# Attention with transposed scores: the causal mask of the row maxima moves from TensorE to DVE, and the second pair of maxima products is spread around the second group of scores

## The chip, the cores and the metric

The kernel runs on one core of a Trainium2 chip. The metric is the device time of one execution in microseconds (us). Five engines work from queues of their own and meet at semaphores: PE (TensorE, matrix products), DVE (VectorE), ACT (ScalarE), POOL (GpSimd) and SP, which here only issues DMAs.

## The reference, cut to what matters

Two layers are computed. The change lies in the attention of the second layer, on 2 samples of 2048 tokens with 16 heads of 16 channels:

```python
q = proj(wq, bq)
k = proj(wk, bk)
v = proj(wv, bv)
scores = jnp.einsum('bhqd,bhkd->bhqk', q, k) * scale
mask = jnp.triu(jnp.full((t, t), NEG, jnp.float32), k=1)
attn = jax.nn.softmax(scores + mask, axis=-1)
out = jnp.einsum('bhqk,bhkd->bhqd', attn, v)
```

## The kernel before

The function `phase_attention` works in 8 groups of 4 heads (4 groups per sample). Queries and keys are cut into 4 chunks `c` of 512 tokens (`CH`), each of 4 tiles of 128. Each group is handled twice: first the row maxima of its scores are found, and 22 turns later (`LAG`) the transposed scores are computed with the maxima as extra rows of the product, put through exp, and multiplied with the values. One turn of PE's loop `for j in range(NS)` serves both: the maxima of step `MSTEPS[j]` for the newer group, and the scores of the step 22 behind. A group has 40 turns. Groups 1 to 7 do both jobs in all turns; group 0 has no scores in its first 22 turns.

**A turn on PE, in program order.** The pair of maxima products for head pair 0 (`maxima(..., 0)`, two matmuls of 48 rows on the two halves of the array, L1352, into two of the three PSUM buffers of `MX`); the transposed scores of head pair 0 and then of pair 1 (`scores_t`, four matmuls each, L1379, into the four banks of `ST`); the pair of maxima products for head pair 1; the product with the values of the step before (`pv`, eight matmuls, L1399); and in some turns one more job that takes a buffer of the same ring of three: `turn_max` (L1410, turns 1, 17, 29, 37) or `turn_out` (L1418, turns 11, 19, 23, 39). A matmul of `scores_t` waits (L1377) until ACT has read its bank.

**The ring.** Each maxima product waits for `mx_free`, so product k waits until DVE has read product k-3. DVE takes the maximum of each with one `tensor_reduce` (L1486). After `turn_max` it copies the row of maxima (L1491), after `turn_out` it divides the output (L1501, L1503), and after the last step of a chunk it reduces the maxima (L1521).

**The masks.** The maxima steps of a chunk begin on the diagonal: turns 0 to 3, 16 to 19, 28 to 31 and 36 to 39. There a product is only 128, 256, 384 and 512 columns wide, and its last 128 columns are masked by adding `above`, a triangle of -1e30, through PE: `pick` (an identity) times `above2`, two matmuls of 64 rows per product (L1360), eight a turn. Before that, the two triangles `above` and `below` and the identity are built by POOL and cut into halves by DMA in `phase_ffn_qkv` (semaphore `halves_in`). The scores have their own diagonal, masked in the same way with `below2` (L1387): turns 6 to 9, 14 to 21 and 34 to 37, of 512, 384, 256 and 128 columns.

**ACT.** It applies exp to the four banks of `ST` in the order written (L1473). In turns 10, 18, 22 and 38, after the third of the four, it also copies the finished output `O` out of PSUM (`act_out`, L1460).

Of the kernel before, what the change touches and what calls it, by code (L numbers as in the profile page):

```python
# [15 lines left out]
P = 128  # L16
# [792 lines left out]
def phase_ffn_qkv(kit, S, early):  # L809
# [8 lines left out]
    with Room(nc, "fq") as r:  # L818
# [15 lines left out]
        above, below = piece[:, 2, 3, 0:P], piece[:, 2, 3, P:2 * P]  # L834
# [37 lines left out]
        with nc.Block() as block:  # L872
            @block.sync
            def _(sp):
                early.issue(sp)
                sp.wait_ge(masks, 2)
                sp.wait_ge(S["identb_ready"], 1)
                for whole, split in zip((above, below, S["identb"]), S["halves"]):
# [237 lines left out]
            def _(pool):  # L1116
                pool.memset(above, 0.0)
                pool.drain()
                pool.memset(below, 0.0)
                pool.drain()  # L1120
                pool.affine_select(out=above, in_=above, compare_op=ALU.is_ge, fill=NEG, base=0,
                                   pattern=[[-1, P]], channel_multiplier=1).then_inc(masks, 1)
# [14 lines left out]
            def _(dve):  # L1137
# [59 lines left out]
                for t in range(LAST):  # L1197
# [16 lines left out]
                    if live(t - 4):  # L1214
                        for m in range(2):
                            half = slice(2 * m, 2 * m + 2)
                            if t == 4 and m == 0:
                                dve.wait_ge(halves_in, 192)
                            dve.wait_ge(p2_ready, 2 * (t - 4) + m + 1)
                            dve.tensor_tensor(piece[:, 2, half], full_qk[:, half], piece[:, 1, half], ALU.subtract).then_inc(p3_ready, 1)  # L1220
# [8 lines left out]
def phase_attention(kit, S):  # L1229
# [20 lines left out]
    N2 = 2 * B  # L1250
    AT = (NS * GH + NC) % 3
    with Room(nc, "att") as r:
# [4 lines left out]
        above2, below2, pick = S["halves"]  # L1257
# [18 lines left out]
        ov_done, o_ready, tr_done = r.sem("ov_done"), r.sem("o_ready"), r.sem("tr_done")  # L1276
        vg_ready, vg_free, steps, consts = r.sem("vg_ready"), r.sem("vg_free"), r.sem("steps"), r.sem("consts")
# [60 lines left out]
        def pe_group(pe, mxg, old, first=False):  # L1338
# [3 lines left out]
            def maxima(c, n, p):  # L1342
                rr, w = n % CT, c - n // CT
                cols = (rr + 1) * P if w == c else CH
                if p == 0 and rr == 0 and c == NC - 1:
                    pe.wait_ge(in_q[mxg[1]][w], LOADS)
                    pe.sem_inc(in_q[mxg[1]][w], -LOADS)
                for half in range(2):
                    k = slice(64 * half, 64 * half + MAIN)
                    pe.wait_ge(mx_free, 1)  # L1350
                    pe.sem_inc(mx_free, -1)  # L1351
                    mm = pe.matmul(MX[:, (u[0] + half) % 3, 0:cols], Q[k, 0, mxg[1], c, p, rr * P:(rr + 1) * P],  # L1352
                                   K[k, 0, mxg[1], w, p, 0:cols], start=True, stop=(w < c))
                    if w < c:
                        mm.then_inc(mx_done, 1)
                if w == c:
                    for part in range(2):
                        for half in range(2):
                            k = slice(64 * half, 64 * half + 64)
                            mm = pe.matmul(MX[:, (u[0] + half) % 3, rr * P:(rr + 1) * P], pick[k, part], above2[k, part],  # L1360
                                           start=False, stop=(part == 1))
                            if part == 1:
                                mm.then_inc(mx_done, 1)
                u[0] += 2

            def scores_t(eg, e, p):
# [6 lines left out]
                for part in range(2):  # L1373
                    for half in range(2):
# [8 lines left out]
                if diag:  # L1383
                    for part in range(2):
                        for half in range(2):
# [79 lines left out]
        def act_group(act, first=False):  # L1465

            for e, (c, n) in enumerate(ESTEPS):
                r0 = (n - CT * c) * P if n >= CT * c else 0
                for p in range(2):
                    for half in range(2):  # L1470
# [3 lines left out]
                        if e == HEADS_AT[c] and (p, half) == (1, 0) and not (first and e == 0):  # L1474
                            act_out(act, (c + 1) % NC)

        def dve_group(dve, mxg, old, first=False):
            ch = Chain(dve, steps)

            def maxima(c, n, p, half):  # L1480
# [5 lines left out]
                return dve.tensor_reduce(mx[:, c % 2, half, p, rr, w:w + 1], MX[:, (u[0] - 1) % 3, 0:cols], AX.X, ALU.max)  # L1486
# [70 lines left out]
        with nc.Block() as block:  # L1557
# [27 lines left out]
            def _(pool):  # L1585
                pool.memset(Vg[:], 1.0)
# [1144 lines left out]
def two_layers(nc, ins, out_d):  # L2731
    with ExitStack() as ctx:
# [20 lines left out]
        S["halves"] = [sb(name, [P, 2, P], BF16) for name in ("above2", "below2", "pick")]  # L2753
# [103 lines left out]
```

## Time and profile before

| what | value |
|---|---|
| median of 3 runs | 2660.43 us (2653.91 to 2663.92) |
| the profiled execution | 2659.1 us |
| its span, from the first to the last instruction | 2657.4 us |
| outside the span | 1.7 us |
| granted TensorE clock, mean | 0.932 |
| attention, from the first maxima product to the last | 993.3 to 1896.9 us of the span |

The span is what instructions of the core cover; the profiled execution's own time is slightly longer. Durations are from that one execution. The attention of 8 groups is a third of the span. A row of a timeline is: start, duration of the merged run, engine, line, operation, written tile <- read tiles, shapes, count, and in brackets the idle time of the engine before it with what ended it. "PEld" is the weight load of a matmul; "DVEq" or "PEq" means that the wait ended in the engine's own sequencer.

### The profile page before, as it was taken

The numbers are of one execution on the slowest core, as the hardware profiler recorded it, in microseconds if no ns is written. First come the engines' busy times: TensorE is split into PE (matmuls) and PEld (weight loads), VectorE is DVE, ScalarE is ACT, GpSimd is POOL, SyncE is SP. The second block draws the span as 40 slices with busy tenths as digits, with TensorE's granted clock in tenths as the row PEclk, the third lists the DMA queues.
The fourth block names the chain that finished last, engine by engine and source line by source line (L and its number), as shares of the span: only waits on it lengthen the run. The fifth ranks groups of instructions, "written<-read, shape, count | busy, mean of one in ns | idle before, by whom it ended". The sixth has DMA issues, their size and how long they took to land. (4 is left out here: it accounts for less than half of the span.)

```text
span 2657.4 us, 46806 instructions
## 1 busy us (share of the span) xinstructions
PE 2277.1 (86%) x14317; PEld 1233.3 (46%) x14317; DVE 1651.4 (62%) x3577; ACT 1355.8 (51%) x2999; POOL 254.4 (10%) x422
## 2 busy tenths in 40 slices
PE   4669999898999958999999999999964787888778
PEld 2335555564666632434343434434343455555545
DVE  5788887625334348888778878878446344463323
ACT  2345555434333321666657666666755455556445
POOL 1011110000000010000000000000034000007201
PEclk7789999999999975999999999999986899999889
DMA  3000000020011122110111101100001000000010
GB/s 104 8 24 16 17 8 9 8 72 22 1 48 36 36 86 69 36 38 26 29 33 29 37 18 35 28 25 2 2 33 32 1 9 9 8 15 28 17 32 9
DMA packets 82307, 72.80 MB, mean 27 GB/s; under 512 B 21542, under 2 KB 79455, under 8 KB 82054
## 3 DMA queue, kind: packets, MB, share of 16 engines
q1 hardware_dynamic: 76102, 66.00, 8.3%
q0 software_dynamic: 3648, 2.15, 0.4%
q8 instruction: 123, 2.02, 0.3%
q10 hardware_dynamic: 2304, 1.58, 0.2%
q14 instruction: 130, 1.06, 0.1%
HBM read 50.05 MB, written 25.79 MB: 29 GB/s over the span
## 5 line engine op out<-in xcount | busy, mean ns | idle before, releaser
L1486 DVE TENSOR_REDUCE att_mx<-att_MX 128x1 f32<-128x512 f32 (+3 forms) x1280 | 704.9, 604 | 138.3 <-DVEq L1484 111.1
L1473 ACT ACTIVATE att_Pr<-att_ST 128x512 f32<-128x512 f32 (+3 forms) x1280 | 581.2, 541 | 300.1 <-ACTq L1472 278.1
L1352 PE MATMUL att_MX<-att_K,att_Q 48*128 48x512 bf16 (+3 forms) x1280 | 347.4, 362 | 54.5 <-PEq L1351 44.5
L1379 PE MATMUL att_ST<-att_Q,att_K 51*128 51x512 bf16 (+7 forms) x2560 | 342.7, 349 | 10.4 <-PEq L1377 9.1
L1399 PE MATMUL att_OV<-att_Pr,att_Vg 128*32 128x512 f32 (+3 forms) x2560 | 302.9, 545 | 0.1
L1352 PEld LDWEIGHTS att_MX<-att_K,att_Q 48*128 48x128 bf16 x1280 | 100.1, 94 | 366.3 <-issue 348.6
L1379 PEld LDWEIGHTS att_ST<-att_Q,att_K 51*128 51x128 bf16 (+1 forms) x2560 | 142.2, 94 | 94.4 <-issue 47.3
L509 PE MATMUL mix_pF<-mix_xm,cmw_Wfk 128*128 128x512 f32 x256 | 121.7, 627 | 19.8 <-DVE mix_xm L744 10.0
L954 PE MATMUL fq_pF<-fq_fT,fq_w1T 128*128 128x512 f32 x256 | 112.3, 593 | 3.1 <-issue 1.6
L527 PE MATMUL mix_pO<-cmw_Wfv,mix_kf 128*128 128x256 f32 x512 | 112.1, 380 | 2.5 <-ACT mix_sg L580 2.5
L969 PE MATMUL fq_pO<-fq_w2T,fq_g 128*128 128x256 f32 x512 | 111.9, 379 | 1.5 <-DVE hT L1176 1.5
L969 PEld LDWEIGHTS fq_pO<-fq_w2T,fq_g 128*128 128x128 f32 x512 | 97.2, 190 | 18.0 <-issue 5.2
L527 PEld LDWEIGHTS mix_pO<-cmw_Wfv,mix_kf 128*128 128x128 f32 x512 | 96.7, 190 | 16.7 <-ACT mix_sg L580 3.4
L571 ACT ACTIVATE mix_kf<-mix_pF 128x512 f32<-128x512 f32 x64 | 37.5, 595 | 128.4 <-PE mix_pF L509 128.4
L488 PE MATMUL mix_pK<-hT,mix_Wb 128*128 128x512 f32 x192 | 100.8, 607 | 0.0
L1360 PE MATMUL att_MX<-above,pick 64*128 64x128 bf16 x1024 | 96.2, 224 | 0.0
L2166 ACT ACTIVATE lgt_Pr<-lgt_pS,lgt_mx 128x128 f32<-128x128 f32 x256 | 90.2, 379 | 6.6 <-ACTq L2164 6.6
L509 PEld LDWEIGHTS mix_pF<-mix_xm,cmw_Wfk 128*128 128x128 f32 x256 | 50.7, 201 | 84.2 <-issue 57.9
L2126 PE MATMUL lgt_pu<-lgt_xT,lgw_Wq 128*128 128x512 f32 x128 | 69.4, 694 | 17.3 <-PEq L2118 17.3
L1057 ACT ACTIVATE fq_g<-fq_pF,fqw_b 128x512 f32<-128x512 f32 x64 | 44.0, 687 | 75.8 <-PE fq_pF L954 75.8
L1387 PE MATMUL att_ST<-below,pick 64*128 64x128 bf16 x1024 | 82.5, 215 | 0.0
L1399 PEld LDWEIGHTS att_OV<-att_Pr,att_Vg 128*32 128x32 f32 x2560 | 50.6, 108 | 66.4 <-issue 53.0
(342 smaller groups left out, 3519.1 us busy)
## 6 DMA issues: line engine op xcount, KB each, us to landing
qk_pieces<-fq_piece SPq DMA_DIRECT2D x48, 256.0 KB, 3.0
att_Q<-qk_pieces SPq DMA_DIRECT2D x384, 32.0 KB, 1.8
att_K<-qk_pieces SPq DMA_DIRECT2D x336, 32.0 KB, 1.8
mix_xin<-in_x SPq DMA_DIRECT2D x8, 512.0 KB, 3.8
mix_xres<-in_x SPq DMA_DIRECT2D x8, 512.0 KB, 4.2
out<-x SPq DMA_DIRECT2D x8, 512.0 KB, 2.9
hT<-in_w SPq DMA_DIRECT2D x2, 1024.0 KB, 8.3
mod_wmod<-in_L_wmod SPq DMA_DIRECT2D x1, 1536.0 KB
```

What stands on the lines that cost most here:

```text
L488: mm = pe.matmul(pK[:, o], W[shift][n][:, q, o * P:(o + 1) * P], hT[:, s, q, 1 - shift:CH + 1 - shift], start=(q == shift == 0), stop=(q = ...
L509: mm = pe.matmul(pF[:, o % 2], Wfk[:, q, o * P:(o + 1) * P], xm[:, 0, q], start=(q == 0), stop=(q == KD - 1))
L527: mm = pe.matmul(pA[:, j], kf[:, q, j * P:(j + 1) * P], Wfv[:, q], start=(q == 0), stop=(q == KH - 1))
L954: mm = pe.matmul(out, w1T[:, q, o * P:(o + 1) * P], fT[:, q], start=(q == 0), stop=(q == KD - 1))
L969: mm = pe.matmul(pO[:, j], g[:, k % 2, q, j * P:(j + 1) * P], w2T[:, q], start=(q == 0), stop=(q == KH - 1))
L1352: mm = pe.matmul(MX[:, (u[0] + half) % 3, 0:cols], Q[k, 0, mxg[1], c, p, rr * P:(rr + 1) * P], K[k, 0, mxg[1], w, p, 0:cols], start=True, ...
L1360: mm = pe.matmul(MX[:, (u[0] + half) % 3, rr * P:(rr + 1) * P], pick[k, part], above2[k, part], start=False, stop=(part == 1))
L1379: mm = pe.matmul(ST[:, 2 * p + half, r0:], K[k, part, eg[1], n // CT, p, n % CT * P:(n % CT + 1) * P], Q[k, part, eg[1], c, p, r0:], start ...
L1399: mm = pe.matmul(OV[32 * h:32 * h + 32, r0:], Vg[:, eg[1], n, h], Pr[:, e % 2, h, r0:], start=(e == HEADS_AT[c]), stop=(e == ENDS[c]), til ...
L1473: act.activation(Pr[:, e % 2, 2 * half + p, r0:], ST[:, 2 * p + half, r0:], ACT.Exp).then_inc(p_ready, 1)
L1486: return dve.tensor_reduce(mx[:, c % 2, half, p, rr, w:w + 1], MX[:, (u[0] - 1) % 3, 0:cols], AX.X, ALU.max)
L2166: last = act.activation(Pr[:, w % 2, h], pS[:, w % 2, h], ACT.Exp, bias=mx[:, w % 2, h:h + 1], accum_out=den[:, w % 2, h:h + 1])
```

## The change

In `maxima` on PE the mask products go, and each call now issues one product (`half` 0 or 1), closed at once. The order of a turn becomes: both products of head pair 0, scores of head pair 0, one product of head pair 1 (half 0), scores of head pair 1, the other product of head pair 1 (half 1), values. The scores of head pair 1 run their halves in the order 1, 0, and ACT's exps follow. On the diagonal DVE uses one `tensor_tensor_reduce` in place of `tensor_reduce`: it adds to the product, in place in PSUM, the last columns of `above` (an fp32 tile of 512 columns, zero but for the triangle in its last 128) and takes the maximum. `above` is built by POOL at the start of the phase, and the preparation of its halves (4 of 12 DMAs) goes.

```diff
-        above, below = piece[:, 2, 3, 0:P], piece[:, 2, 3, P:2 * P]
+        below = piece[:, 2, 3, 0:P]
...
-                sp.wait_ge(halves_in, 192)
+                sp.wait_ge(halves_in, 128)
...
+    HALVES = (0, 1), (1, 0)
...
-            def maxima(c, n, p):
+            def maxima(c, n, p, half):
...
-                for half in range(2):
-                    k = slice(64 * half, 64 * half + MAIN)
-                    pe.wait_ge(mx_free, 1)
-                    pe.sem_inc(mx_free, -1)
-                    mm = pe.matmul(MX[:, (u[0] + half) % 3, 0:cols], Q[k, 0, mxg[1], c, p, rr * P:(rr + 1) * P],
-                                   K[k, 0, mxg[1], w, p, 0:cols], start=True, stop=(w < c))
-                    if w < c:
-                        mm.then_inc(mx_done, 1)
-                if w == c:
-                    for part in range(2):
-                        for half in range(2):
-                            k = slice(64 * half, 64 * half + 64)
-                            mm = pe.matmul(MX[:, (u[0] + half) % 3, rr * P:(rr + 1) * P], pick[k, part], above2[k, part],
-                                           start=False, stop=(part == 1))
-                            if part == 1:
-                                mm.then_inc(mx_done, 1)
-                u[0] += 2
+                k = slice(64 * half, 64 * half + MAIN)
+                pe.wait_ge(mx_free, 1)
+                pe.sem_inc(mx_free, -1)
+                pe.matmul(MX[:, u[0] % 3, 0:cols], Q[k, 0, mxg[1], c, p, rr * P:(rr + 1) * P],
+                          K[k, 0, mxg[1], w, p, 0:cols], start=True, stop=True).then_inc(mx_done, 1)
+                u[0] += 1
...
-                    for half in range(2):
+                    for half in HALVES[p]:
...
-                    maxima(*MSTEPS[j], 0)
+                    for half in range(2):
+                        maxima(*MSTEPS[j], 0, half)
...
-                    for p in range(2):
-                        scores_t(eg, e, p)
+                    scores_t(eg, e, 0)
                 if mxg is not None:
-                    maxima(*MSTEPS[j], 1)
+                    maxima(*MSTEPS[j], 1, 0)
+                if eg is not None:
+                    scores_t(eg, e, 1)
+                if mxg is not None:
+                    maxima(*MSTEPS[j], 1, 1)
...
-                        if e == HEADS_AT[c] and (p, half) == (1, 0) and not (first and e == 0):
+                        if e == HEADS_AT[c] and (p, half) == (1, 1) and not (first and e == 0):
...
-                return dve.tensor_reduce(mx[:, c % 2, half, p, rr, w:w + 1], MX[:, (u[0] - 1) % 3, 0:cols], AX.X, ALU.max)
+                best, part = mx[:, c % 2, half, p, rr, w:w + 1], MX[:, (u[0] - 1) % 3, 0:cols]
+                if w < c:
+                    return dve.tensor_reduce(best, part, AX.X, ALU.max)
+                return dve.tensor_tensor_reduce(part, part, above[:, CH - cols:], 1.0, 2 * NEG, ALU.add, ALU.max, best)
...
+                pool.memset(above[:], 0.0)
+                pool.drain()
+                pool.affine_select(out=above[:, CH - P:], in_=above[:, CH - P:], compare_op=ALU.is_ge, fill=NEG, base=0,
+                                   pattern=[[-1, P]], channel_multiplier=1).then_inc(above_ready, 1)
...
+                dve.wait_ge(above_ready, 1)
```

## Rows read from the trace of the kernel before

**Rows 1.** The page, its first line: the span and its instructions.

```profile
span 2657.4 us, 46806 instructions
```

**Rows 2.** Busy time by stretch: group 0 (engines, clock, DMA share, GB/s).

```profile
993.30:1101.30 108.00, 97.42 (x607) 31.38 (x607) 88.01 (x166) 36.28 (x74) 4.14 (x17) 0.69 0.23 62
```

**Rows 3.** Groups by line and shape: count, busy us, mean ns, idle before.

```profile
L1486 DVE TENSOR_REDUCE att_mx<-att_MX 128x1 f32<-128x512 f32 x896 | 559.8, 683 | 51.3 <-DVEq L1484 39.8 <-PE att_MX L1352 2.9 <-PE att_MX L1360 1.8
...
L1360 PE MATMUL att_MX<-above,pick 64*128 64x128 bf16 x1024 | 96.2, 224 | 0.0
...
L1486 DVE TENSOR_REDUCE att_mx<-att_MX 128x1 f32<-128x256 f32 x128 | 48.3, 419 | 35.8 <-DVEq L1484 31.8 <-PE att_MX L1360 4.0
```

**Rows 4.** Timeline of turn 13 of group 2, a turn off the diagonal.

```profile
1249.77 0.39 PE L1352 MATMUL att_MX<-att_K,att_Q 48*128 48x512 bf16 x2
...
1250.30 2.48 DVE L1486 TENSOR_REDUCE att_mx<-att_MX 128x1 f32<-128x512 f32 x4 [0.19 <-DVEq L1484]
...
1251.11 0.09 PEld L1352 LDWEIGHTS att_MX<-att_K,att_Q 48*128 48x128 bf16 x1 [0.36 <-issue]
...
1251.44 1.06 PE L1399 MATMUL att_OV<-att_Pr,att_Vg 128*32 128x512 f32 x8
...
1252.44 0.39 PE L1352 MATMUL att_MX<-att_K,att_Q 48*128 48x512 bf16 x2
```

**Rows 5.** Timeline of turn 31 of group 2: on the diagonal, 512 columns.

```profile
1300.72 0.39 PE L1352 MATMUL att_MX<-att_K,att_Q 48*128 48x512 bf16 x2
...
1301.37 2.71 DVE L1486 TENSOR_REDUCE att_mx<-att_MX 128x1 f32<-128x512 f32 x4 [0.45 <-DVEq L1484]
...
1302.62 1.07 PE L1399 MATMUL att_OV<-att_Pr,att_Vg 128*32 128x512 f32 x8
...
1303.62 0.39 PE L1352 MATMUL att_MX<-att_K,att_Q 48*128 48x512 bf16 x2
```

**Rows 6.** Timeline of turns 29 and 30 of group 2: 256 and 384 columns.

```profile
1295.18 0.28 PE L1352 MATMUL att_MX<-att_K,att_Q 48*128 48x256 bf16 x2
...
1297.78 0.34 PE L1352 MATMUL att_MX<-att_K,att_Q 48*128 48x384 bf16 x2
...
1298.66 1.02 DVE L1486 TENSOR_REDUCE att_mx<-att_MX 128x1 f32<-128x384 f32 x2 [0.44 <-DVEq L1484]
```

**Rows 7.** Timeline of turns 11, 18 and 19 of group 2: waits for ACT.

```profile
1244.06 0.59 PE L1379 MATMUL att_ST<-att_Q,att_K 51*128 51x512 bf16 x3 [0.22 <-PEq L1377]
...
1244.80 1.06 PE L1399 MATMUL att_OV<-att_Pr,att_Vg 128*32 128x512 f32 x8
...
1262.17 0.65 PE L1352 MATMUL att_MX<-att_K,att_Q 48*128 48x384 bf16 x2
...
1263.73 1.57 ACT L1473 ACTIVATE att_Pr<-att_ST 128x512 f32<-128x512 f32 x3 [2.20 <-ACTq L1472]
...
1266.43 0.48 PE L1379 MATMUL att_ST<-att_Q,att_K 51*128 51x384 bf16 x3 [0.21 <-PEq L1377]
...
1268.88 0.39 PE L1352 MATMUL att_MX<-att_K,att_Q 48*128 48x512 bf16 x2
```

**Rows 8.** Timeline of turn 12 of group 2, behind an output turn.

```profile
1247.86 0.37 PE L1352 MATMUL att_MX<-att_K,att_Q 48*128 48x512 bf16 x1 [0.21 <-PEq L1351]
1248.47 0.37 PE L1352 MATMUL att_MX<-att_K,att_Q 48*128 48x512 bf16 x1 [0.24 <-PEq L1351]
```

**Rows 9.** Line L1832, a `tensor_tensor_reduce` of a later phase: ns min/median/max.

```profile
L1832 DVE CUSTOM_DVE_ANT_0 rts_dump<-rts_h,rows x64: 412/421/877, 1971.0 to 2041.0; 128x256 f32<-128x256 f32 x64
L1832 DVE DVE_READ_ACCUMULATOR2_ANT rts_dots<- x64: 75/79/85, 1971.4 to 2041.4; 128x1 f32 x64
```

**Rows 10.** Timeline of the start of group 0, turns 0 to 4.

```profile
994.00 0.49 DVE L1486 TENSOR_REDUCE att_mx<-att_MX 128x1 f32<-128x128 f32 x2 [4.39 <-PE att_MX L1360]
...
1003.24 7.26 DVE L1486 TENSOR_REDUCE att_mx<-att_MX 128x1 f32<-128x512 f32 x12 [0.39 <-PE att_MX L1360]
```

**Rows 11.** Timeline of POOL at the start of the phase.

```profile
988.43 3.51 POOL L1586 MEMSET att_Vg<- 128x4096 f32 x1 [29.72 <-POOLq L58]
```

More of the change, by code:

```diff
@@ L875, in _ @@
                 early.issue(sp)
-                sp.wait_ge(masks, 2)
+                sp.wait_ge(masks, 1)
                 sp.wait_ge(S["identb_ready"], 1)
-                for whole, split in zip((above, below, S["identb"]), S["halves"]):
+                for whole, split in zip((below, S["identb"]), S["halves"]):
                     for half in range(2):
@@ L1116, in _ @@
             def _(pool):
-                pool.memset(above, 0.0)
-                pool.drain()
                 pool.memset(below, 0.0)
                 pool.drain()
-                pool.affine_select(out=above, in_=above, compare_op=ALU.is_ge, fill=NEG, base=0,
-                                   pattern=[[-1, P]], channel_multiplier=1).then_inc(masks, 1)
                 pool.affine_select(out=below, in_=below, compare_op=ALU.is_ge, fill=NEG, base=0,
@@ L1217, in _ @@
                             if t == 4 and m == 0:
-                                dve.wait_ge(halves_in, 192)
+                                dve.wait_ge(halves_in, 128)
                             dve.wait_ge(p2_ready, 2 * (t - 4) + m + 1)
@@ L1256, in phase_attention @@
         Pr = r.sb("Pr", [P, 2, GH, CH])
-        above2, below2, pick = S["halves"]
+        below2, pick = S["halves"]
+        above = r.sb("above", [P, CH])
         mx = r.sb("mx", [P, 2, 2, 2, CT, NC])
@@ L1276, in phase_attention @@
         ov_done, o_ready, tr_done = r.sem("ov_done"), r.sem("o_ready"), r.sem("tr_done")
+        above_ready = r.sem("above_ready")
         vg_ready, vg_free, steps, consts = r.sem("vg_ready"), r.sem("vg_free"), r.sem("steps"), r.sem("consts")
@@ L1338, in pe_group @@
         def pe_group(pe, mxg, old, first=False):
-            def maxima(c, n, p):
+            def maxima(c, n, p, half):
                 rr, w = n % CT, c - n // CT
                 cols = (rr + 1) * P if w == c else CH
-                if p == 0 and rr == 0 and c == NC - 1:
+                if p == half == rr == 0 and c == NC - 1:
                     pe.wait_ge(in_q[mxg[1]][w], LOADS)
                     pe.sem_inc(in_q[mxg[1]][w], -LOADS)
-                for half in range(2):
-                    k = slice(64 * half, 64 * half + MAIN)
-                    pe.wait_ge(mx_free, 1)
-                    pe.sem_inc(mx_free, -1)
-                    mm = pe.matmul(MX[:, (u[0] + half) % 3, 0:cols], Q[k, 0, mxg[1], c, p, rr * P:(rr + 1) * P],
-                                   K[k, 0, mxg[1], w, p, 0:cols], start=True, stop=(w < c))
-                    if w < c:
-                        mm.then_inc(mx_done, 1)
-                if w == c:
-                    for part in range(2):
-                        for half in range(2):
-                            k = slice(64 * half, 64 * half + 64)
-                            mm = pe.matmul(MX[:, (u[0] + half) % 3, rr * P:(rr + 1) * P], pick[k, part], above2[k, part],
-                                           start=False, stop=(part == 1))
-                            if part == 1:
-                                mm.then_inc(mx_done, 1)
-                u[0] += 2
+                k = slice(64 * half, 64 * half + MAIN)
[4 more added lines that the diff above has]
+                u[0] += 1
             def scores_t(eg, e, p):
@@ L1384, in scores_t @@
                     for part in range(2):
-                        for half in range(2):
+                        for half in HALVES[p]:
                             k = slice(64 * half, 64 * half + 64)
@@ L1469, in act_group @@
                 for p in range(2):
-                    for half in range(2):
+                    for half in HALVES[p]:
                         act.wait_ge(st_done, 1)
@@ L2752, in two_layers @@
         S["wmod1"] = whole[:, 2 * KH * D:2 * KH * D + KD * 6 * D].rearrange("p (k n) -> p k n", k=KD)
-        S["halves"] = [sb(name, [P, 2, P], BF16) for name in ("above2", "below2", "pick")]
+        S["halves"] = [sb(name, [P, 2, P], BF16) for name in ("below2", "pick")]
         S["raw_in"] = ctx.enter_context(nc.semaphore("raw_in"))
```

## The prediction, made before the changed kernel was run

> **What bounds the kernel now.** I read the page first. Its span is 2657.4 us [rows 1]; the change touches only the attention, so I went to its groups by time, then to the instructions by line and shape, and then, since neither PE nor DVE is idle for long there, to the timeline of single turns. The reader is to see what releases what within one turn, because the maxima and the scores share PE, and a ring of three buffers ties PE to DVE.
>
> A turn off the diagonal [rows 4] is a closed loop. The first pair of products is issued at 1249.77. DVE begins to read the first at 1250.30 (0.53 later) and needs 683 ns [rows 3], to 1250.98. That read frees the buffer of the fourth product, whose weights load at 1251.11 (0.13 later). The product with the values follows at 1251.44 (0.33), and the next turn's first pair, queued behind it, at 1252.44 (1.00). The sum is 0.53 + 0.68 + 0.13 + 0.33 + 1.00 = 2.67 us. DVE's four reads take 2.48 us and it then idles 0.19, waiting for PE. The third product is not in this loop, and neither are the scores, which end before 1251.11. So issuing the third product earlier gains nothing in such a turn: I put zero on 21 or so of the 40 turns of a group. If the loop did not cover it, a product would cost 0.2.
>
> **The masks on PE.** There are 1024 mask products [rows 3], 8 in each of 128 turns. In a diagonal turn of 512 columns [rows 5] the same loop reads 1300.72, 1301.37 (0.65), plus 0.68 and 0.13, 1302.62 (0.44), 1303.62 (1.00): 2.90 us. Against rows 4 that is 0.12 more ahead of DVE's first read and 0.11 more between the fourth product and the values. Both are masks, and both go: 0.23 a turn where PE or this loop sets the time, 0.11 where DVE's first read is late for a reason of its own.
>
> **The new DVE operation.** No row before shows it reading PSUM and writing PSUM with this pair of operations. The nearest is L1832, the same instruction kind on 256 fp32 columns from SBUF [rows 9]: 421 ns at the median and a second instruction, the accumulator read, of 79. The reduce of 256 columns that it replaces takes 419 [rows 3]. In a stream the second one overlaps the tail of the first, as successive reduces overlap too, so I take the throughput as equal and the end 0.02 later. Bounds: nothing at all below (it cannot be cheaper, it reads and writes more), and above, a second cycle per column: the rows of 256 and 512 columns lie 264 ns apart, so 264 more per 256 columns and 528 more per 512. L1832's longest, 877 ns, lies near that end, but it is the rare one of 64 and the median sits at 421, so I take the lower end plus 0.03 for a slower start after a wait.
>
> Here the pages speak against the change. The Trainium skill (Vector Engine (DVE) Microarchitecture Reference, section 7, Points that are easy to get wrong) says that an operation of this family with two non-bf16 sources in SBUF runs at half throughput, as no read port is left for the accumulator. L1832 has two fp32 sources in SBUF and does not show it at its median. By the rule, and carried over to a source in PSUM, the time would be that of the DVE rival below.
>
> **The sum, group by group.** For one of the 7 groups that do both jobs:
>
> - 512 columns, turns 3 and 31: 0.23 less 0.02 for the later end, 0.21 each, 0.42.
> - 256 columns, turns 1, 17, 29, 37: 2.60 us for turn 29 with its `turn_max` [rows 6]. All eight masks are on PE's path or the loop's; 0.21 each, 0.84.
> - 128 columns at turns 16, 28, 36, and 384 at turns 2 and 30: DVE's first read waits for DVE's own maxima work or for the copy of the row. Turn 30 starts at 1297.78, and DVE starts at 1298.66 after 0.44 idle in its own queue [rows 6]. Only the masks behind the fourth product count: 0.11 less 0.02, 0.09 each, 0.45.
> - Turns 18 with 19 and 38 with 39: two diagonal turns of 384 and 512 columns with ACT's fifth operation between them. Turns 18 and 19 take 6.71 us (1262.17 to 1268.88) [rows 7]. The pair of products in turn 18 stretches over 0.65 instead of 0.34 [rows 6, 7]: the second waits for DVE to read turn 17's last product, and the scores and exps (1263.73) wait behind it. With turn 17's last product issued earlier, that wait goes (0.31), and so do the masks ahead of the scores (0.12). The exps start some 0.45 earlier, and PE's wait for the fourth (1266.43) ends as much earlier. Behind that wait come now the rest of the scores, two products and four masks; then only one product, which saves 0.2. Together 0.65 a pair, 1.30.
> - Turns 11 and 23: the same wait for ACT off the diagonal. PE stands at 1244.06 and reaches the values at 1244.80 [rows 7]. The third product now moves into the shadow of the wait: 0.2 each, 0.40. This is the gain of the new order.
> - Turn 0: it follows an output turn, so the third product waits until DVE has divided the output, as in turn 12, where it comes only at 1247.86 after 0.21 idle [rows 8]. Four score products are queued behind it now. With 128 columns the fourth product would have been free sooner, so they show: a loss of 0.10.
> - Turns 12, 20 and 24: the fourth product comes 0.61 after the third (1248.47) [rows 8], because DVE has to read the first. Four scores on two halves of the array take about 0.44, which fits in. Zero; 0.4 each if that cover were gone.
> - Turns 6, 14, 34: scores of 512 columns with `below` masks. The halves are no longer balanced before the fourth product, and PE becomes the limit: 0.12, 0.12 and 0.04 lost, 0.28.
>
> That is 0.42 + 0.84 + 0.45 + 1.30 + 0.40 - 0.10 - 0.28 = 3.03 us, times 7 is 21.2.
>
> Group 0 runs at a granted clock of 0.69 [rows 2] and its first 22 turns have no scores, so the masks stand bare between PE and DVE. From DVE's first read at 994.00 to the third read of turn 3 at 1003.24 [rows 10] are 9.24 us, while the 14 reads need 4 x 0.21 (128 columns, rows 10), 4 x 0.34 (between its neighbours), 4 x 0.47 [rows 6] and 2 x 0.60 [rows 4] = 5.3. Some 3.9 go. Turns 16 to 19 also hold DVE's own maxima work, so I take 2.5 there. Its second half has the entries above from turn 23 on, 1.7. Together 8.1.
>
> The slower start of the new operation, 0.03 at 11 or so turns of 8 groups, gives 2.5 back. The sum is 21.2 + 8.1 - 2.5 = 27 us.
>
> Edits at no cost: POOL's building of `above` (512 columns at the rate of 4096 in 3.51 us is 0.44, from 988.43 on) [rows 11] ends long before DVE's first read at 994.00 [rows 10]. With the triangle behind it I estimate under 1 us, which is what it would cost uncovered. The wait for it stands once, ahead of everything on DVE. `Vg` is filled that much later and is not read before turn 22. Four DMAs fewer on SP's queue in the phase before stand behind a wait that is not at its end. The reversed halves on ACT leave its count and its place for `O` as they are.
>
> The profiled execution took 2659.1 us, 1.7 around its span: 2659.1 - 27 = 2632. The median of the runs lies 1.3 above it, so I say 2633.
>
> **The rivals.**
>
> - *The queue behind the third product* (13 in 100). In turns 0, 12, 20 and 24 the scores now stand behind a product that waits for DVE. For it: the wait in rows 8. Against it: the fourth product waits 0.61 anyway. If the scores' 0.44 showed in full in all four turns, 1.8 a group and 14 us would go: 2647, and with the exps late as well 2651, which is no change that can be told.
> - *DVE at two cycles a column* (7 in 100), the one on the other side. Four reads of 512 columns would take 4 x 1.13 = 4.5 us against a turn of 2.9, so turns 3, 19, 31 and 39 grow by 1.0 to 1.6, those of 384 columns by 0.5, and the shorter ones only lose their gain: 5 to 6 us a group, near 2705. It decides from about 0.2 us more per operation than the reduce.
> - *The clock* (6 in 100). PE does less. If the granted clock fell in a group or two from 1.0 as it does in group 0, a group would last some 20 us longer: 2665 to 2690. Nothing in the other groups speaks for it; their PE queue is as dense as before.
> - *The plain turns shorten too* (12 in 100): the fourth product comes out closer to the scores and the values start sooner. With 0.1 in each of some 20 turns of 7 groups, 14 us: 2618. Against it stands the loop of rows 4.
> - *My forecast* (62 in 100): 2622 to 2645.
>
> **How the numbers follow.** A measurement of this kernel tells about 0.5% (13 us) from no change. Faster: 0.62 + 0.12 = 0.74. Same: 0.14. Slower: 0.12. The range reaches from below the case of the plain turns, 2613, to 2650, and leaves out the two slow cases and part of the first rival.
>
> **What the next profile would show.** Turns off the diagonal stay at 2.67. Turns 3 and 31 come to about 2.69, turn 29 to about 2.39, turns 18 and 19 together to about 6.05. L1360 is gone; the new DVE instruction takes about 686 ns at 512 columns, with 79 for the accumulator read. Group 0 is 8 us shorter, the others 3. It would be wrong if that instruction took over 880 ns at 512 columns, if in turns 12 and 24 the values started more than 0.33 behind the fourth product, or if a group ran below a granted clock of 0.95.

## The result: 0.7% faster, in the direction forecast, with 19 us less attention where 27 were forecast

The median of the changed kernel is 2637.6 us (five runs, 2635.2 to 2642.6) against 2660.4 before (2652.2 to 2663.9): the ratio is 0.9927, interval 0.9912 to 0.9942. Timed again it came to 0.9931 (0.9917 to 0.9945). The forecast was 2633 with a range of 2613 to 2650: the time lies in the range, but 2633 would be a ratio of 0.990, which lies outside both intervals. The ratio of each experiment is to runs of the kernel before that were taken beside it; their medians are 2657.5 to 2658.7, so the first set, with 2660.4, makes the gain look 2 to 3 us larger than the others would. The profiled execution took 2642.56 us; its first line answers to [rows 1]:

```profile
span 2640.8 us, 45266 instructions
```

The attention, from the start of the first maxima product to the start of the last (993.3 to 1895.0 before, which is 1.9 earlier than the end given in the table of the kernel before), took 901.7 us before and 882.3 after, 19.4 less (19.7 in the second profile of the same kernel), where the forecast was 27. In the table a turn lasts from its first maxima product to that of the next turn; the numbers are medians over groups 1 to 7, in us; for the pairs of turns and for all 40 they are sums of such medians. E1 to E7 are the experiments below.

```
turn            before after |  E1    E2    E3    E4    E5    E6    E7
0   (128)        3.08  3.39  | 3.12  3.41  3.30  3.04  3.39  3.30  2.98
1   (256)        2.59  2.47  | 2.47  2.59  2.37  2.47  2.41  2.47  2.41
2   (384)        2.94  2.93  | 2.93  2.94  2.83  2.93  2.88  2.93  2.88
3   (512)        2.90  2.78  | 2.78  2.90  2.67  2.78  2.72  2.78  2.72
11  (ACT waits)  4.05  3.85  | 4.05  3.85  3.85  3.85  3.85  3.85  3.85
12               3.40  3.41  | 3.41  3.41  3.39  3.41  3.41  3.49  3.42
13  (plain)      2.67  2.67  | 2.67  2.67  2.67  2.67  2.67  2.78  2.67
16  (128)        2.21  2.21  | 2.21  2.23  2.21  2.21  2.15  2.36  2.15
17  (256)        2.17  2.04  | 2.04  2.16  2.04  2.04  1.98  2.04  1.98
18+19 (384+512)  6.70  6.33  | 6.48  6.43  6.32  6.33  6.22  6.32  6.21
31  (512)        2.90  2.78  | 2.78  2.90  2.78  2.78  2.72  2.78  2.72
34               2.75  2.83  | 2.83  2.75  2.75  2.91  2.83  2.85  2.91
38+39 (384+512)  6.48  6.05  | 6.25  6.17  6.05  6.05  5.94  6.05  5.95
all 40 turns   111.76 110.25 |110.68 111.24 109.78 110.00 109.46 112.87 109.13
group 0        108.0  101.1  |101.1  102.7  100.8  101.0  100.3  105.2  100.3
attention      901.7  882.3  |887.1  892.9  881.8  881.2  877.4  907.2  875.2
```

Turn 23 moves as 11, turns 29 and 37 as 17, turn 30 as 2. The same turn varies by 0.02 between profiles, but turn 34 takes anything from 2.75 to 3.03 from group to group, before (2.75 to 2.91) and after, so I read nothing from its median. The 1.9 us that the turns (10.6) and group 0 (6.9) leave of the 19.4 lie mostly at the two wraps of the loop that handles two groups at a time (group 2 to 3 and 4 to 5), turns 39, 0 and 1, which last longer than the medians in every kernel. In the changed kernel PE stands 2.70 us at the ring there (to 1321.41), and then the granted clock is 0.50 for 6.8 us (1322.3 to 1329.1, and again 1547.6 to 1554.4); the kernel before has two such stretches of the same length.

Three experiments have one such stretch more, which the kernel before and both profiles of the changed kernel lack: in E1, E2 and E5 the clock is 0.50 for 3.4 us from turn 23 of group 3 on, and that turn lasts 6.2, 5.8 and 6.4 us against 4.3 to 4.4 in the other two kernels. That puts 1.5 to 2 us into their bottom row; whether the edits bring it or it varies from run to run is not shown. (E5 gets 0.6 of it back, as its second stretch at a wrap is only 3.4 us long.) The medians are free of it.

Group 0, the row that answers to [rows 2] (stretch, its length, busy us by engine, granted clock, DMA share, GB/s). It is 6.9 us shorter at nearly the same clock, and in group 1 the clock is 1.00 in both. Of the 6.9, 5.6 lie in the first 22 turns, where the clock is 0.50 in both kernels, so that gain isn't a change of clock. Turn 24 is different: the clock rises to 1.00 there in both, but 2.4 us into the turn in the kernel before and 1.3 us into it in the changed kernel, and the turn is 0.53 shorter.

```profile
996.56:1097.66 101.10, 96.47 (x479) 26.84 (x480) 90.35 (x231) 36.49 (x74) 5.05 (x20) 0.71 0.25 65
```

Now the groups by line and shape of the changed kernel, which answer to [rows 3]: the reduce has not changed, and the new operation takes 724 ns where I had put 686. Its second instruction, the accumulator read, takes 141 and not 79.

```profile
L1480 DVE TENSOR_REDUCE att_mx<-att_MX 128x1 f32<-128x512 f32 x768 | 474.4, 682 | 25.7 <-DVEq L1476 24.5
...
L1481 DVE CUSTOM_DVE_ANT_0 att_MX<-att_MX,att_above 128x512 f32<-128x512 f32 x128 | 85.3, 724 | 6.4 <-DVEq L1476 6.3
...
L1481 DVE DVE_READ_ACCUMULATOR2_ANT att_mx<- 128x1 f32 x512 | 72.3, 141 | 0.0
L1481 DVE CUSTOM_DVE_ANT_0 att_MX<-att_MX,att_above 128x384 f32<-128x384 f32 x128 | 67.8, 590 | 15.0 <-DVEq L1476 15.0
...
L1481 DVE CUSTOM_DVE_ANT_0 att_MX<-att_MX,att_above 128x256 f32<-128x256 f32 x128 | 51.0, 455 | 24.3 <-DVEq L1476 24.3
```

The timeline of turn 31 of group 2, which answers to [rows 5]. From the first product to DVE's read it takes 0.57, from there to the weights of the fourth product 0.88, to the values 0.33 and to the next turn 1.00: 2.78. No step holds masks any more. What is new stands in the second step: the weights follow the *accumulator read* (its end at 1295.74) by 0.12, and that ends 0.06 behind the operation.

```profile
1294.41 0.39 PE L1350 MATMUL att_MX<-att_K,att_Q 48*128 48x512 bf16 x2
...
1294.98 0.70 DVE L1481 CUSTOM_DVE_ANT_0 att_MX<-att_MX,att_above 128x512 f32<-128x512 f32 x1 [0.42 <-DVEq L1476]
...
1295.60 0.14 DVE L1481 DVE_READ_ACCUMULATOR2_ANT att_mx<- 128x1 f32 x1
...
1295.86 0.09 PEld L1350 LDWEIGHTS att_MX<-att_K,att_Q 48*128 48x128 bf16 x1 [0.47 <-issue]
...
1296.19 1.06 PE L1387 MATMUL att_OV<-att_Pr,att_Vg 128*32 128x512 f32 x8
...
1297.19 0.39 PE L1350 MATMUL att_MX<-att_K,att_Q 48*128 48x512 bf16 x2
```

Turn 13, off the diagonal, answers to [rows 4]. The third product now starts at 1245.14, ahead of the second scores, and this gains nothing: 0.54, 0.81, 0.33 and 1.00 add up to the old 2.68.

```profile
1244.47 0.39 PE L1350 MATMUL att_MX<-att_K,att_Q 48*128 48x512 bf16 x2
...
1245.01 2.48 DVE L1480 TENSOR_REDUCE att_mx<-att_MX 128x1 f32<-128x512 f32 x4 [0.25 <-DVEq L1476]
...
1245.14 0.37 PE L1350 MATMUL att_MX<-att_K,att_Q 48*128 48x512 bf16 x1
...
1245.82 0.09 PEld L1350 LDWEIGHTS att_MX<-att_K,att_Q 48*128 48x128 bf16 x1 [0.37 <-issue]
...
1246.15 1.06 PE L1387 MATMUL att_OV<-att_Pr,att_Vg 128*32 128x512 f32 x8
...
1247.15 0.39 PE L1350 MATMUL att_MX<-att_K,att_Q 48*128 48x512 bf16 x2
```

Turns 11 and 18 answer to [rows 7]. Behind PE's wait for ACT (scores at 1238.81) only one product is left, and the values start 0.54 behind the scores instead of 0.74. In turn 18 the first pair still stretches over 0.53 (0.65 before), so the wait for turn 17's last read has shrunk and not gone.

```profile
1238.81 0.59 PE L1367 MATMUL att_ST<-att_Q,att_K 51*128 51x512 bf16 x3 [0.20 <-PEq L1365]
...
1239.04 0.38 PE L1350 MATMUL att_MX<-att_K,att_Q 48*128 48x512 bf16 x1
...
1239.35 1.06 PE L1387 MATMUL att_OV<-att_Pr,att_Vg 128*32 128x512 f32 x8
...
1256.77 0.53 PE L1350 MATMUL att_MX<-att_K,att_Q 48*128 48x384 bf16 x2
```

Turn 0 is the one that got longer. Before, all eight score products (1213.28 to 1214.46) run while DVE divides the output, and the values follow the fourth product's masks:

```profile
1213.28 1.18 PE L1379 MATMUL att_ST<-att_Q,att_K 51*128 51x512 bf16 x8
...
1215.04 1.06 PE L1399 MATMUL att_OV<-att_Pr,att_Vg 128*32 128x512 f32 x8
```

After, PE stands 0.75 at the third product (the line it waits at is L1349, the ring), and four of the scores come behind it. From the third product to the values are 0.82 (0.47 before, 1214.57 to 1215.04), and the scores fill them. The fourth product no longer waits for DVE there: it starts 0.41 behind the end of DVE's accumulator read (median of groups 1 to 7), where it starts 0.15 behind it in turns 1, 3, 16, 29 and 31:

```profile
1209.36 0.21 PE L1350 MATMUL att_MX<-att_K,att_Q 48*128 48x128 bf16 x1 [0.75 <-PEq L1349]
...
1209.51 0.74 PE L1367 MATMUL att_ST<-att_Q,att_K 51*128 51x512 bf16 x4
...
1210.18 1.06 PE L1387 MATMUL att_OV<-att_Pr,att_Vg 128*32 128x512 f32 x8
```

### The profile page after: what moved, and what is told of

The parts are those of the page before. It is cut to its first block and busy times, and to the rows that moved or that the text cites. A ratio compares the mean times of both kernels' runs of the same rounds, so it can differ in the third digit from the quotient of the medians.

```text
span 2640.8 us, 45266 instructions
## 1 busy us (share of the span) xinstructions
PE 2264.9 (86%) x13293; PEld 1203.8 (46%) x13293; DVE 1669.6 (63%) x4089; ACT 1360.7 (52%) x2999; POOL 250.9 (10%) x422
## 3 DMA queue, kind: packets, MB, share of 16 engines
q14 instruction: 132, 1.08, 0.1%
## 5 line engine op out<-in xcount | busy, mean ns | idle before, releaser
L1480 DVE TENSOR_REDUCE att_mx<-att_MX 128x1 f32<-128x512 f32 x768 | 474.4, 682 | 25.7 <-DVEq L1476 24.5
L1350 PE MATMUL att_MX<-att_K,att_Q 48*128 48x512 bf16 (+3 forms) x1280 | 375.2, 362 | 49.3 <-PEq L1349 45.7
L1367 PE MATMUL att_ST<-att_Q,att_K 51*128 51x512 bf16 (+7 forms) x2560 | 396.2, 349 | 12.9 <-PEq L1365 10.9
L1481 DVE CUSTOM_DVE_ANT_0 att_MX<-att_MX,att_above 128x384 f32<-128x384 f32 (+3 forms) x512 | 238.2, 520 | 60.8 <-DVEq L1476 53.6
L1367 PEld LDWEIGHTS att_ST<-att_Q,att_K 51*128 51x128 bf16 (+1 forms) x2560 | 149.9, 94 | 107.2 <-issue 54.6
L1375 PE MATMUL att_ST<-below,pick 64*128 64x128 bf16 x1024 | 89.4, 215 | 0.0
```

The costliest lines, as they stand in the source:

```text
L1350: pe.matmul(MX[:, u[0] % 3, 0:cols], Q[k, 0, mxg[1], c, p, rr * P:(rr + 1) * P], K[k, 0, mxg[1], w, p, 0:cols], start=True, stop=True).the ...
L1367: mm = pe.matmul(ST[:, 2 * p + half, r0:], K[k, part, eg[1], n // CT, p, n % CT * P:(n % CT + 1) * P], Q[k, part, eg[1], c, p, r0:], start ...
L1480: return dve.tensor_reduce(best, part, AX.X, ALU.max)
L1481: return dve.tensor_tensor_reduce(part, part, above[:, CH - cols:], 1.0, 2 * NEG, ALU.add, ALU.max, best)
```

## The experiments

**E1, the masks alone.** The order of products, scores and halves, and the place of ACT's copy of `O`, are those of before; the masks are on DVE. The edit is against the changed kernel.

```diff
-    HALVES = (0, 1), (1, 0)
+    HALVES = (0, 1), (0, 1)
...
-                    scores_t(eg, e, 0)
-                if mxg is not None:
-                    maxima(*MSTEPS[j], 1, 0)
-                if eg is not None:
-                    scores_t(eg, e, 1)
+                    for p in range(2):
+                        scores_t(eg, e, p)
                 if mxg is not None:
-                    maxima(*MSTEPS[j], 1, 1)
+                    for half in range(2):
+                        maxima(*MSTEPS[j], 1, half)
```

> The masks go to DVE as in the changed kernel, but the order of products, scores and halves is that of the kernel before. Theory (the masks carry the gain; the new order gives 0.2 us each in turns 11 and 23 and about 0.2 in turns 19 and 39, and costs 0.3 in turn 0): turns 3 and 31 stay at the changed kernel's 2.78, turn 29 at 2.47, turns 11 and 23 go back to 4.05, turn 0 goes back to about 3.05, turns 6 and 14 do not change. Together 0.4 to 0.6 us a group more than in the changed kernel, 3 to 5 us in all: about 2641 us, ratio to the kernel before 0.992 to 0.995. Rival (the new order carries the gain, since it frees the scores from DVE): the time goes most of the way back, to 2652 or more, and turns 3 and 31 to 2.85 or more.

Measured: 2640.4 us (2638.9 to 2648.9), ratio 0.9931 (0.9918 to 0.9945); the attention takes 887.1. The named turns came out within 0.07 of the theory. In turn 11 the two products stand behind the wait again:

```profile
1238.63 0.59 PE L1367 MATMUL att_ST<-att_Q,att_K 51*128 51x512 bf16 x3 [0.22 <-PEq L1365]
...
1238.86 0.57 PE L1350 MATMUL att_MX<-att_K,att_Q 48*128 48x512 bf16 x2
...
1239.37 1.06 PE L1387 MATMUL att_OV<-att_Pr,att_Vg 128*32 128x512 f32 x8
```

The values start 0.74 behind the scores, as before. So the masks carry 14.6 of the 19.4 us, and some 16 without the extra stretch at half clock. The order adds a net 0.43 us a full group: it gains in turns 11, 23, 18 with 19 and 38 with 39, and loses 0.27 in turn 0. The rival, by which it carries the gain, asked for 2652 us or more and 2.85 in turns 3 and 31; both are out.

**E2, the order alone.** The masks stay on PE; of the second pair each product is followed by its own masks (in the kernel before, both products stand ahead of the masks of both). The edit is against the kernel before; the reversed halves of the scores and of ACT are left out here.

```diff
-                for half in range(2):
+                for half in halves:
...
-                        for half in range(2):
+                        for half in halves:
...
+                    scores_t(eg, e, 0)
                 if mxg is not None:
-                    maxima(*MSTEPS[j], 1)
+                    maxima(*MSTEPS[j], 1, (0,))
+                if eg is not None:
+                    scores_t(eg, e, 1)
+                if mxg is not None:
+                    maxima(*MSTEPS[j], 1, (1,))
```

> The new order alone: the masks stay on PE, each group of masks right behind its products. Theory: turns 11 and 23 come to 3.85, turn 0 to about 3.4, turns 18 with 19 and 38 with 39 lose about 0.2 a pair, turns 3 and 31 stay within 0.05 of the 2.90 of the kernel before, group 0 loses nothing in its first 22 turns. Together 0.3 to 0.6 us a group less than before, 2 to 4 us in all: 2655 to 2658, ratio 0.998 to 1.000. Rival (the new order carries the gain): 2645 or less, ratio 0.995 or less, and group 0 is 5 us or more shorter.

Measured: 2648.0 us (2643.9 to 2650.7), ratio 0.9960 (0.9946 to 0.9973), over twice the gain of my theory. The turns of the full groups behave as it says (0.52 a group in the medians), but group 0 is 5.3 us shorter, which is what the rival had said of it. Of this, 3.7 us lie in its first 22 turns, where I expected nothing. No scores exist there, so only the splitting of the pair can do it. The other 1.6 lie in turns 23, 24 and 39; in turn 24 the whole turn runs at full clock, of which 2.4 us ran at half clock before. DVE before, in turn 2 of group 0, gets its reads by twos, with a wait ahead of each two, as in [rows 10]:

```profile
1001.56 1.29 DVE L1486 TENSOR_REDUCE att_mx<-att_MX 128x1 f32<-128x512 f32 x2 [0.53 <-PE att_MX L1360]
...
1003.24 0.69 DVE L1486 TENSOR_REDUCE att_mx<-att_MX 128x1 f32<-128x512 f32 x1 [0.39 <-PE att_MX L1360]
```

In E2 it gets three in a row:

```profile
1001.75 1.89 DVE L1490 TENSOR_REDUCE att_mx<-att_MX 128x1 f32<-128x512 f32 x3 [0.38 <-PE att_MX L1361]
```

Before, the third product was not finished until the masks behind the fourth had run, and the fourth waits in the ring for DVE. Splitting the pair opens this knot, and by the program's order taking the masks off PE opens it as well. That is why E1 (14.6 us) and E2 (8.8) together are more than the change (19.4): in the first 22 turns of group 0 each has most of the same gain (5.6 and 3.7, and 5.6 with both).

**E3, the price of the new operation.** In turns 1, 2 and 3 a plain `tensor_reduce` reads as many columns. It reads columns left of the triangle twice, so this kernel leaves the maxima of the triangle itself out.

```diff
+                if rr and c == 3:
+                    step = (0, 0, P // 2, P)[rr]
+                    twice = bass.AP(tensor=part.tensor, offset=part.offset, ap=[part.ap[0], [step, 2], [1, cols // 2]])
+                    return dve.tensor_reduce(best, twice, AX.XY, ALU.max)
```

> The changed kernel, but in turns 1, 2 and 3 of each group (the diagonal tiles of 256, 384 and 512 columns of the last chunk) DVE uses a plain tensor_reduce over as many columns; it reads columns left of the triangle twice, so the triangle's own maxima are left out of the computation there. Turns 17 to 19 and 29 to 31 keep the new operation and are the control. Theory (what is missing of my forecast in the diagonal turns lies in the new DVE operation, about 40 ns more in itself and a later release behind its accumulator read): turn 3 falls from 2.78 to 2.67 to 2.70, turn 1 from 2.47 to 2.35 to 2.40, turn 2 from 2.93 to 2.82 to 2.86, while turns 29, 30 and 31 stay at 2.47, 2.94 and 2.78. Rival (it lies in the order of the products, or in PE): turns 1, 2 and 3 stay within 0.03 of 2.47, 2.93 and 2.78.

Measured, in a single run of 2644.1 us, by which the time can't be compared: 2.37, 2.83 and 2.67 in turns 1, 2 and 3, and 2.47, 2.93 and 2.78 in the controls 29, 30 and 31. Turn 3:

```profile
1215.59 0.39 PE L1350 MATMUL att_MX<-att_K,att_Q 48*128 48x512 bf16 x2
...
1216.12 2.48 DVE L1484 TENSOR_REDUCE att_mx<-att_MX 128x1 f32<-128x512 f32 x4 [0.53 <-DVEq L1476]
...
1216.93 0.09 PEld L1350 LDWEIGHTS att_MX<-att_K,att_Q 48*128 48x128 bf16 x1 [0.37 <-issue]
```

The steps are 0.53 and 0.81 instead of 0.57 and 0.88. The new operation costs 0.10 to 0.11 a turn, at 256, 384 and 512 columns alike. It also shows what the masks were worth on PE in turns 1, 2 and 3: 0.22, 0.11 and 0.23, the forecast's numbers.

The price comes apart in the trace, in medians over groups 1 to 7 of turns 3 and 31. DVE's first read starts 0.04 later (0.576 behind the first product, 0.535 with the plain reduce in E3). The operation, as the first behind a wait, takes 0.700 where the reduce takes 0.692. The accumulator read ends 0.06 behind it. The fourth product then starts 0.146 behind the instruction that releases its buffer, be it the accumulator read or the plain reduce. So of the 0.11 the late release is the largest part, and the 41 ns by which the operation's mean (724 against 683) is longer hardly enter: the loop of a turn holds only the first of the four reads.

**E4, the queue behind the third product.** In the four turns behind an output turn both groups of scores stand ahead of the third product again.

```diff
+    AFTER_OUT = 0, 12, 20, 24
...
                     scores_t(eg, e, 0)
+                    if j in AFTER_OUT:
+                        scores_t(eg, e, 1)
                 if mxg is not None:
                     maxima(*MSTEPS[j], 1, 0)
-                if eg is not None:
+                if eg is not None and j not in AFTER_OUT:
                     scores_t(eg, e, 1)
```

> The changed kernel, but in the four turns behind an output turn (0, 12, 20 and 24) both groups of scores stand ahead of the third product again. Theory (in turn 0 the scores were queued behind the third product, which waits for DVE to divide the output; in the others the fourth product's wait covers them): turn 0 falls from 3.39 to 3.05 to 3.15, turns 12, 20 and 24 stay within 0.05. About 0.3 us a group, 2 us in all: ratio 0.990 to 0.993, which cannot be told from the changed kernel by the time but by the turns. Rival (turn 0 is longer because DVE's first read there is the new operation): turn 0 stays at 3.35 or more. Second rival (the queue costs in turns 12, 20 and 24 too): these fall by 0.1 or more each.

Measured: 2639.6 us (2629.2 to 2641.4), ratio 0.9916 (0.9897 to 0.9935). Turn 0 is back at 3.04, turns 12, 20 and 24 stay. Turn 0 with its scores ahead of the ring's wait:

```profile
1206.42 1.16 PE L1368 MATMUL att_ST<-att_Q,att_K 51*128 51x512 bf16 x8
...
1207.92 0.53 PE L1351 MATMUL att_MX<-att_K,att_Q 48*128 48x128 bf16 x2 [0.34 <-PEq L1350]
...
1208.38 1.07 PE L1388 MATMUL att_OV<-att_Pr,att_Vg 128*32 128x512 f32 x8
```

The values follow the third product by 0.46 instead of 0.82. That the new operation, as DVE's first read, makes turn 0 longer is excluded by this: E4 keeps it. By the run times alone E4 can't be told from the changed kernel.

**E5, the masked product to SBUF.** Only where the operation writes its columns changes.

```diff
+        masked = r.sb("masked", [P, 3, CH])
...
-                return dve.tensor_tensor_reduce(part, part, above[:, CH - cols:], 1.0, 2 * NEG, ALU.add, ALU.max, best)
+                return dve.tensor_tensor_reduce(masked[:, (u[0] - 1) % 3, 0:cols], part, above[:, CH - cols:], 1.0, 2 * NEG, ALU.add, ALU.max, best)
```

> The changed kernel, but the masked product is written to a ring of three SBUF tiles and not back in place into PSUM. Theory (the write into PSUM makes the new operation 24 to 41 ns dearer than the reduce): it falls from 724 to 690 ns or less at 512 columns, and turns 3 and 31 from 2.78 to about 2.75; about 0.05 a diagonal turn, 1 to 4 us in all, ratio 0.989 to 0.993. Rival (the price lies in the accumulator read and the kind of instruction, not in where the columns go): 715 to 730 ns, turns 3 and 31 stay at 2.78, and the time is that of the changed kernel, ratio 0.991 to 0.995.

Measured: 2629.3 us (2628.4 to 2635.5), ratio 0.9893 (0.9876 to 0.9909), 5.0 us of attention less, somewhat more than the theory's upper end of 4. By line and shape:

```profile
L1482 DVE CUSTOM_DVE_ANT_0 att_masked<-att_MX,att_above 128x512 f32<-128x512 f32 x128 | 81.4, 687 | 8.8 <-DVEq L1477 8.0
...
L1482 DVE DVE_READ_ACCUMULATOR2_ANT att_mx<- 128x1 f32 x512 | 42.6, 83 | 0.0
```

Both lengths are within 4 ns of what I had forecast for the operation in place (686 and 79). Turn 31 of group 2:

```profile
1292.42 0.39 PE L1351 MATMUL att_MX<-att_K,att_Q 48*128 48x512 bf16 x2
...
1293.00 0.69 DVE L1482 CUSTOM_DVE_ANT_0 att_masked<-att_MX,att_above 128x512 f32<-128x512 f32 x1 [0.54 <-DVEq L1477]
...
1293.62 0.08 DVE L1482 DVE_READ_ACCUMULATOR2_ANT att_mx<- 128x1 f32 x1
...
1293.82 0.09 PEld L1351 LDWEIGHTS att_MX<-att_K,att_Q 48*128 48x128 bf16 x1 [0.41 <-issue]
```

The read ends at 1293.70 and the weights follow by 0.12, as in the changed kernel; that step is 0.82 instead of 0.88. The write back into PSUM costs 0.06 of the 0.11: the accumulator read ends only 0.01 behind the operation here, and 0.06 in the changed kernel. What is left lies ahead of the operation (0.58 against the reduce's 0.53), with 0.01 behind it (0.82 against 0.81).

**E6, the new operation everywhere.** Off the diagonal it adds a tile of zeros.

```diff
-                if w < c:
-                    return dve.tensor_reduce(best, part, AX.X, ALU.max)
-                return dve.tensor_tensor_reduce(part, part, above[:, CH - cols:], 1.0, 2 * NEG, ALU.add, ALU.max, best)
+                plus = zero[:, 0:cols] if w < c else above[:, CH - cols:]
+                return dve.tensor_tensor_reduce(part, part, plus, 1.0, 2 * NEG, ALU.add, ALU.max, best)
```

> The changed kernel, but the products off the diagonal are also reduced by the new operation, with an added tile of zeros: 1280 of them and not 512. Theory (each turn of 512 columns that is set by the loop of the ring pays 0.11 for the new operation, as turn 3 does against a turn off the diagonal): the plain turns go from 2.67 to 2.78, turn 3 stays at 2.78. Some 24 turns of 8 groups by 0.11 are 21 us more than the changed kernel: about 2658, ratio 0.998 to 1.003. Rival (the price is the operation's own 41 ns by four, or it is hidden): the plain turns go to 2.71 or less, the time to 2645 or less. Second rival (a stream of them is slower, since each accumulator read holds DVE): plain turns of 2.9 or more, 2680 or more.

Measured: 2667.0 us (2661.1 to 2668.2), ratio 1.0027 (1.0015 to 1.0038): slower than before the change. The ratio is the theory's (0.998 to 1.003); the time is 9 us above its 2658, in part because that was worked out from the changed kernel's first set of runs. The plain turns are at the theory's 2.78; turns 9, 16, 28 and 36 grew by 0.13 to 0.16 and group 0 by 4.1, so the attention takes 24.9 more rather than 21. The price of 0.11 is seen in turns that held no mask before, and it doesn't grow in a stream.

**E7, both repairs.** E5, and in turn 0 alone the scores ahead of the third product.

```diff
                     scores_t(eg, e, 0)
+                    if j == 0:
+                        scores_t(eg, e, 1)
...
-                if eg is not None:
+                if eg is not None and j != 0:
                     scores_t(eg, e, 1)
```

> The changed kernel with two edits together: the masked product goes to a ring of three SBUF tiles, and in turn 0 alone both groups of scores stand ahead of the third product. Theory (the two repair what the change lost): turn 0 falls to 3.00 to 3.10, turns 3 and 31 to 2.72, turns 17 and 37 to 1.98, turns 11 and 23 keep their 3.85. The sum of the 40 turns falls from 110.25 to 109.1 or so, by 1.1 us a group, of which 0.35 is turn 0: 2628 to 2632, ratio 0.988 to 0.991. Rival (the loss of turn 0 only moves, because turn 1 then waits for ACT or for DVE): turn 1 grows by what turn 0 gives back, and the time is that of the kernel with the SBUF tiles alone, 2631 or more.

Measured: 2633.9 us (2631.9 to 2635.0), ratio 0.9908 (0.9892 to 0.9923). The time is above the theory's 2628 to 2632 and where the rival put it (2631 or more), but the rival's mechanism is out: turn 1 does not grow. By the trace it has the shortest attention of all, 875.2 us, with turn 0 at 2.98. Its run times are not better than E5's (the intervals overlap), so the 2 us between them are seen in the turns and not in the time. The fastest kernel by time is E5, by trace E7.

**The changed kernel again.**

> The changed kernel as it is, timed again on the same chip and beside the same runs of the kernel before. Theory: ratio 0.991 to 0.994 and the same turns as in its first profile within 0.02, except the start of the attention, which lay 3.3 us later in that profile than in the profile before. If that shift belongs to the change, it returns here at 996 to 997; if it is a variation from run to run, the start lies anywhere from 993 to 997.

Measured: 2641.2 us (2636.0 to 2645.2), ratio 0.9931 (0.9917 to 0.9945), the turns within 0.02 but for turn 34. The attention starts at 995.8 here and at 996.6 in the first profile of the changed kernel. The kernels with the new preparation start between 994.6 (E6) and 996.6; of the two with the old one, E2 starts at 995.0 and the kernel before, in its one profile, at 993.3. So the start varies by itself, and whether a part of the 3.3 us belongs to the change is not shown.

## Why the prediction was right, and where it missed

- **The loop of a plain turn, zero gain:** right, 2.67 in every kernel but E6.
- **The masks, 0.23 where the loop sets the time and 0.11 behind the fourth product:** right, shown by E3.
- **The new operation:** here the prediction mis-sized one term. It took "throughput as equal and the end 0.02 later", from an operation that writes to SBUF [rows 9]. In place in PSUM the operation's mean is 41 ns above the reduce's and its accumulator read 62 ns longer than the forecast's 79, and the ring is released behind that read, 0.07 later where 0.02 was forecast: 0.11 a turn instead of 0.05. Turns 3 and 31 came to 2.78 for 2.69, and turn 29 to 2.47 for 2.39. With the write to SBUF (E5) my numbers hold: 687 for 686, 83 for 79, 2.72 in turn 3 for 2.69 and the 0.03 of the slow start. Of the 7.6 us of attention missed, E5 gives back 5.0 (882.3 against 877.4), and 6.3 by the medians and group 0, which leave out its extra stretch at half clock. The term also took the whole gain of the turns of 128 and 384 columns (0.09 each forecast, 0.00 measured).
- **Two cycles a column:** excluded. Between 128 and 512 columns the operation grows by 414 ns in place, 1.08 ns a column, and by 396 to SBUF, the reduce by 1.03 ns a column. The prediction carried over to it the half throughput that the Trainium skill (Vector Engine (DVE) Microarchitecture Reference, section 7, Points that are easy to get wrong) states for `S2S2D2_STT` with two non-bf16 sources in SBUF. It is not seen here with one source in PSUM and one in SBUF, nor at the median of L1832 with both in SBUF; that either instruction is an `S2S2D2_STT` is a reading of the prediction's, which no run shows.
- **Turns 11 and 23, 0.2 each from the order:** right (0.20), by E1 and E2.
- **The pairs 18/19 and 38/39, 0.65 each:** too much; 0.37 and 0.43 (0.48 and 0.54 in E5). The step "that wait goes (0.31)" failed: the pair of products in turn 18 stretches over 0.53 where it was 0.65, so 0.12 went and not 0.31.
- **Turn 0, a loss of 0.10:** the right place and sign, mis-sized: 0.31, and E4 shows that it is the queue behind the third product. The prediction saw that a product of 128 columns leaves little cover and let 0.10 of the scores' 0.44 show. DVE needs only 0.3 for such a read, so next to none is left: the values come 0.35 later behind the third product than before.
- **Turns 12, 20 and 24, zero:** right, E4 changes nothing there. The rival of the queue is true in one turn of four.
- **Turns 6, 14 and 34, a loss of 0.28:** wrong: 6 and 14 stay at 2.67, and turn 34 varies by more than was forecast for it.
- **Group 0, 8.1 us:** 6.9. Turns 0 to 4 gave 3.1 for 3.9, turns 16 to 20 2.6 for 2.5, the second half 1.3 for 1.7, with 0.5 in turn 24, where the clock rises earlier. The cause named, bare masks between PE and DVE, is only a part: E2, with all the masks still there, has 3.7 of the 5.6 us of the first 22 turns, and so most of it was the knot between the pair's masks and the ring.
- **The clock:** the mean is 0.69 before and 0.71 after in group 0, 0.97 in groups 3 and 5 and 1.00 in the others in both; the rival of the clock is out.

A full group was forecast to gain 3.03 us and gained 1.51 in the medians, half of it. That the total came as near as it did is partly luck: 1.9 us were gained outside the medians, which I had not forecast, and the median of the runs fell by 22.8 in the first set but by 17.5 in the second.

## What to carry to other kernels

Price an operation by a row with the same destination as well as the same sources, and find which of its instructions releases the buffer. Here it was the one that reads the accumulator, so its 0.06 counted once a turn. Moving an instruction ahead of work on an in-order queue gains only where the queue was to wait for something else at that point (turns 11 and 23), and loses where the moved instruction itself waits longest (turn 0). When two products share their trailing work, the first is finished only behind the second's wait; issue each with its own.

## What the runs showed of the hardware that I had not expected

- `tensor_tensor_reduce` from PSUM and SBUF takes 724, 590, 455 and 310 ns at 512, 384, 256 and 128 columns with its result in place in PSUM, and 687, 555, 422 and 291 with it in SBUF. Its accumulator read takes 141 and 83 ns.
- PE's waiting product starts 0.146 us behind the end of the accumulator read, and 0.146 behind the end of a plain reduce. The accumulator read ends 0.058 behind the operation when the result goes to PSUM, and 0.008 behind it when it goes to SBUF (turns 3 and 31).
- DVE's first read after a wait comes 0.03 to 0.04 later when it is this operation and not a reduce (turns 3, 16 and 29).
